# Two-layer graph kernel: adjacency loads of 2 MB on four semaphores in place of 1 MB on eight

## What was changed

One load now carries two chunks (2 MB read, 512 KB written): 4 loads a group in place of 8, 128 rows of twice the length. The semaphores adj_here are four instead of eight, one for each pair, and the waits of VectorE and TensorE go to the pair's. A load into the shared slot waits until both of its chunks have been split in the group ahead. The order of the loads among GpSimd's other work is the same.

```diff
--- before.py
+++ after.py
@@ -68,6 +68,8 @@
 HB = NJ // XH
 NT = 3
 KACT = 3
+LD = 2
+NLD = NCH // LD
 SUMS = (8, 16, 24)
 LATE = (NJ - NT * NB) // 4
 PAIRED = NB - 1
@@ -172,7 +174,7 @@
             return [sem(n) for n in names.split()]
 
         x_here = [sem(f"x_here{h}") for h in range(XH)]
-        adj_here = [sem(f"adj_here{c}") for c in range(NCH)]
+        adj_here = [sem(f"adj_here{q}") for q in range(NLD)]
 
         w_here, w0_here, a_here = sems("w_here w0_here a_here")
         consts, ident_made = sems("consts ident_made")
@@ -266,17 +268,18 @@
                 pool.wait_ge(ve_made, q + 1)
                 p.tensor_tensor(rs[:, r], ve[:, r], half[:, :], ALU.pow).then_inc(x_devs, 1)
 
-            def load(g, c, n, to):
+            def load(g, q, n, to):
+                w = LD * CH
                 if n:
-                    pool.wait_ge(adj_here[c], 16 * n)
-                pool.dma_start(to[:, c * CH:(c + 1) * CH].bitcast(F8),
-                               adj_in[g * P:(g + 1) * P, c * CH:(c + 1) * CH]).then_inc(adj_here[c], 16)
-
-            def load_adj(g, cs):
-                for c in cs:
+                    pool.wait_ge(adj_here[q], 16 * n)
+                pool.dma_start(to[:, q * w:(q + 1) * w].bitcast(F8),
+                               adj_in[g * P:(g + 1) * P, q * w:(q + 1) * w]).then_inc(adj_here[q], 16)
+
+            def load_adj(g, qs):
+                for q in qs:
                     if g > KEEP:
-                        pool.wait_ge(neg_made, (g - 1) * NCH + c + 1)
-                    load(g, c, g, M[:, slot(g, g >= KEEP):slot(g, g >= KEEP) + NJ * IG])
+                        pool.wait_ge(neg_made, (g - 1) * NCH + LD * q + LD)
+                    load(g, q, g, M[:, slot(g, g >= KEEP):slot(g, g >= KEEP) + NJ * IG])
 
             def deviations(g):
                 pool.wait_ge(var_made, g + 1)
@@ -308,14 +311,14 @@
             early = NT * NB
             for q in range(XQ):
                 x_deviations(q)
-                load_adj(0, (2 * q, 2 * q + 1))
+                load_adj(0, (q,))
             pool.wait_ge(x_devs, XQ)
             p.tensor_scalar(rsc[:, :], rs[:, :], SC, 0.0, ALU.mult, ALU.add).then_inc(rsc_made, 1)
             pool.wait_ge(less_max, 1)
             pool.wait_ge(si_made, 2)
             e_args(0, early)
-            load_adj(1, range(NCH))
-            load_adj(2, range(NCH))
+            load_adj(1, range(NLD))
+            load_adj(2, range(NLD))
             deviations(0)
             pool.wait_ge(si_late, 1)
             e_args(early, NJ)
@@ -328,18 +331,18 @@
             pool.dma_start(s_row[:, NT * IG:], s_dram[NT * IG:].partition_broadcast(P)).then_inc(row_here, 16)
             pool.wait_ge(lone_summed, 1)
             for g in range(1, KEEP - 1):
-                load_adj(g + 2, range(NCH))
+                load_adj(g + 2, range(NLD))
                 deviations(g)
             for g in range(KEEP - 1, NG - 2):
-                load_adj(g + 2, range(NCH // 2))
+                load_adj(g + 2, range(NLD // 2))
                 deviations(g)
-                load_adj(g + 2, range(NCH // 2, NCH))
+                load_adj(g + 2, range(NLD // 2, NLD))
             deviations(NG - 2)
             deviations(NG - 1)
             pool.wait_ge(block_summed, NG * NCH * NB)
             for m, g in enumerate(AGAIN):
-                for c in range(NCH):
-                    load(g, c, NG + m, again_of(m))
+                for q in range(NLD):
+                    load(g, q, NG + m, again_of(m))
 
 
         @block.scalar
@@ -593,7 +596,7 @@
             def split_pos(g, c, t, late=False):
                 o = (c % 2) * CH
                 m = M[:, ds(slot(g, late) + c * CH, CH)].bitcast(U32)
-                dve.wait_ge(adj_here[c], 16 * g + 16)
+                dve.wait_ge(adj_here[c // LD], 16 * g + 16)
                 dve.wait_ge(act_keys, t + 1)
                 if not (isinstance(t, int) and t < 2):
                     dve.wait_ge(block_summed, (t - 1) * NB)
@@ -944,8 +947,8 @@
                 g, b0, nb = ROUNDS[r]
                 if g in AGAIN:
                     src = again_of(g - KEEP)
-                    if j % CJ == 0:
-                        pe.wait_ge(adj_here[j // CJ], 16 * (NG + 1 + g - KEEP))
+                    if j % (LD * CJ) == 0:
+                        pe.wait_ge(adj_here[j // (LD * CJ)], 16 * (NG + 1 + g - KEEP))
                 else:
                     src = M[:, slot(g, g >= KEEP):slot(g, g >= KEEP) + NJ * IG]
                 if j == 0 and r >= 4:
```

## The computation

```python
h = jnp.maximum(_layernorm(x), 0.0)
# layer 0
h = h @ W0.T
s_i = h @ a[:F];  s_j = h @ a[F:]
e = leaky_relu(s_i[:, None] + s_j[None, :], negative_slope=0.2)
att = softmax(where(adj > 0, e, -9e15), axis=1)
x = x + att @ h
# layer 1
h = jnp.maximum(_layernorm(x), 0.0)
x = x + relu((adj * adj @ h) @ W1 + b1)
```

## Baseline

| | |
|---|---|
| median of 3 runs | 397.81 us |
| profiled execution, its own time | 397.56 us |
| span of the profile | 395.8 us |
| TensorE busy (matmul) | 382.2 us, 97% |
| VectorE busy | 226.0 us, 57% |
| ScalarE busy | 205.7 us, 52% |
| GpSimd busy | 74.9 us, 19% |
| software DMA queue: packets, MB | 11792, 22.30 |
| chunk load, median from issue to landing | 11.1 us |
| TensorE's granted clock | 1.00 |

### One profiled run, no edit

The page is one execution under the profiler, slowest core; times in us unless marked ns, Lnnn a source line. Parts: engine busy times, 40 slices in busy tenths (PEclk is TensorE's granted clock), DMA queues, the critical chain, the costliest instruction groups (busy, mean ns, idle before and its releaser), DMA issues.

```text
span 395.8 us, 8586 instructions
## 1 busy us (share of the span) xinstructions
PE 382.2 (97%) x3334; PEld 303.9 (77%) x3334; DVE 226.0 (57%) x731; ACT 205.7 (52%) x445; POOL 74.9 (19%) x141
## 2 busy tenths in 40 slices
PE   3899999999999999999999999999999999999996
PEld 2798888988988988988988988987544554554596
DVE  5767889897777777777777777775210310110112
ACT  4779998677668667668667668652110000000000
POOL 4953100038051060021131130020242000000000
PEclk9999999999999999999999999999999999999999
DMA  7999999003999969502859855000099992000000
GB/s 239 99 109 106 107 108 108 9 3 104 124 107 107 107 66 107 50 1 27 79 56 77 80 54 53 0 1 0 3 103 107 125 125 46 27 19 10 27 28 28
DMA packets 15127, 27.05 MB, mean 68 GB/s; under 512 B 1920, under 2 KB 2816, under 8 KB 14976
## 3 DMA queue, kind: packets, MB, share of 16 engines
q0 software_dynamic: 11792, 22.30, 55.4%
q1 hardware_dynamic: 3024, 4.39, 3.2%
q10 hardware_dynamic: 288, 0.07, 0.1%
HBM read 87.56 MB, written 2.11 MB: 227 GB/s over the span
## 4 chain that ended last, share of the span: by engine, by line
PE 86%; ACT 9%; POOL 2%; DVE 1%; DMA 1%; issue 0%; SPq 0%
PE aux L956 28%; PE acc L872 25%; PE aux L875 19%; ACT XAB L416 5%; PE acc L880 4%; PE acc L878 3%; ACT key L381 3%; PE acc L939 2%; PE aux L913 2%; DMA x<-x_dram 1%; PE aux L788 1%; PE aux L907 1%; POOL rs L267 1%; ACT M L355 1%; POOL M L272 1%; PE aux L818 1%
## 5 line engine op out<-in xcount | busy, mean ns | idle before, releaser
L872 PE MATMUL acc<-XAB,pos 128*128 128x258 f16 x1008 | 225.1, 273 | 1.4 <-DVE neg L608 1.4
L875 PE MATMUL aux<-XAB,neg 128*128 128x258 f16 x672 | 151.0, 272 | 0.0
L381 ACT ACTIVATE key<-s_now,bsj 128x512 fp8e4<-128x512 f32 x192 | 123.6, 710 | 31.5 <-DVE neg L608 30.2
L872 PEld LDWEIGHTS acc<-XAB,pos 128*128 128x128 fp8e4 x1008 | 98.3, 98 | 11.5 <-DVE neg L608 2.1
L956 PE MATMUL aux<-M,h 128*128 128x512 fp8e4 x384 | 84.2, 379 | 0.0
L880 PE MATMUL acc<-XAB,neg 128*128 128x129 f16 x336 | 74.9, 223 | 0.0
L878 PE MATMUL acc<-XAB,neg 128*128 128x129 f16 x336 | 73.7, 219 | 0.0
L875 PEld LDWEIGHTS aux<-XAB,neg 128*128 128x128 fp8e4 x672 | 65.4, 97 | 8.0
L956 PEld LDWEIGHTS aux<-M,h 128*128 128x128 f16 x384 | 37.5, 98 | 43.5
L601 DVE TENSOR_TENSOR pos<-M,key 128x512 uint32<-128x512 uint32 x64 | 44.2, 691 | 43.9 <-PE acc L880 29.0
L769 DVE TENSOR_TENSOR tt<-acc,b 128x128 f32<-128x128 f32 x32 | 7.2, 284 | 90.6 <-PE acc L939 90.6
(11 more groups left out here) (105 smaller groups left out, 311.8 us busy)
## 6 DMA issues: line engine op xcount, KB each, us to landing
M<-adj_dram POOLq DMA_DIRECT2D x64, 256.0 KB, 11.1
XAB<-adj_dram POOLq DMA_DIRECT2D x16, 256.0 KB, 19.7
x<-x_dram SPq DMA_DIRECT2D x8, 256.0 KB, 4.7
out_dram<-x SPq DMA_DIRECT2D x7, 256.0 KB, 2.0
s_row<-s_dram POOLq DMA_DIRECT2D x1, 1280.0 KB, 7.0
out_dram<-x SPq DMA_DIRECT2D x1, 128.0 KB, 1.8
out_dram<-x SPq DMA_DIRECT2D x2, 64.0 KB, 1.5
w<-w_dram ACTq DMA_DIRECT2D x1, 64.0 KB, 4.1
```

The source lines that it names most:

```text
L381: last = a(key[:, o + k * IG:o + (k + 1) * IG].bitcast(F8), s_now[:, :], ACT.Relu, bias=bsj[:, j:j + 1], scale=BIG, saturate=False)
L872: mm(acc[b][:, 0:2 * W], dp, XA[:, j, :, :].rearrange("p k w -> p (k w)"), start=first, stop=end, skip_group_check=True)
L875: last = mm(aux[b][:, 0:2 * W], dn, XB[:, j, :, :].rearrange("p k w -> p (k w)"), start=first, stop=end, skip_group_check=True)
```

## Expected

TensorE was taken to bound nearly the whole span (97% busy), leaving only the start-up to gain. Two quarters at 0.54 us of GpSimd issue time gave 397.8 - 1.1 = 396.7 us, range 396.2 to 397.9.

## On the chip

New time over old: 0.9974, so close to no change.

The kernel after took 396.61 us (median; 395.95 to 397.32), the kernel before 397.66 us beside it. The ratio is 0.9974, 95% interval 0.9966 to 0.9981: 1.05 us, or 0.26%, less.

A forecast was written before the change was run, and what follows sets the result against it.

The forecast's parts named there:

- a gain of 1.1 us: Start-up: each quarter of x loses 0.54 us of GpSimd issue time; two quarters stand ahead of ScalarE's release, 1.1 us earlier.
- The cost goes by the load, not by its bytes: GpSimd's issues: 2 MB costs what 1 MB does, as s_row's 558 ns suggested; if by bytes, 397.8 us (same: 0.26).
- ScalarE could follow: Start-up: ScalarE's second quarter starts at about 9.95 instead of 10.35, ends at 12.4; the third starts at about 12.6.
- The later arrival of a pair: Adjacency loads: waiting for both chunks costs nothing in group 0; later groups refill with some 30 us to spare.
- the strongest way to end slower: Load queue: double-length rows move at half rate at worst, groups 1 and 2 wait, about 405 us (slower: 0.06).
- the 20 us of GpSimd time saved: Later groups: the issues saved there lie on a GpSimd that is 19% busy; no gain was counted for them.

## Afterwards

### Why the prediction was right

The forecast was 396.7 us, from a gain of 1.1 us; measured were 396.61 us and a gain of 1.05 us (ratio 0.9974).

**The main cause** is the issue time of the adjacency loads on GpSimd, between the quarters of x. Before, GpSimd spent two issues after each quarter's deviations (1.30 us in the first quarter, 1.15 us in the others), and after the change one (0.75 us, then 0.61 us). Two quarters stand ahead of the means that release ScalarE's third relu, so these should come 2 x 0.54 = 1.08 us earlier; counted from the first x they came 1.07 us earlier, and the rest of the kernel is a chain that moved up with them. With group 0 alone put back to single chunks the kernel took 397.89 us, against 397.88 us for the kernel before; with group 0 alone in pairs it took 396.69 us. In the first of these two kernels, the 36 other loads stayed in pairs and gave nothing.

**The cost goes by the load, not by its bytes.** This was inferred ahead of the change from the issue of one load with much longer rows, 558 ns. It held over a factor of four in bytes: in group 0, half chunks took 557 ns each at the median, single chunks 1.15 us for two, and pairs 0.61 us for one. With four issues a quarter the kernel took 400.15 us, 2.27 us more than before, for 2 x 2 more issues of about 0.54 us on the chain. The counts agree: the queue's 11792 packets became 6032, so 40 loads fewer took 5760 packets away, 144 for each, with one row on each of 128 partitions whatever its length. The number of rows hardly matters either. In the kernel before, GpSimd also issues four stores of 4 KB with 32 rows each (L325), and an issue took 499 ns at the median, against 547 ns for a chunk's 128 rows (min, median, max in ns):

```profile
L325 POOL DMA_DIRECT2D s_dram<-si_squares x4: 496/499/613, 90.4 to 92.2; - x4
...
L272 POOL DMA_DIRECT2D M<-adj_dram x64: 527/547/754, 8.7 to 238.0; - x64
```

So nearly all of an issue is a fixed price. What it consists of, no run shows. The Trainium skill, DMA: Bandwidth & Descriptors, section SWDGE vs HWDGE vs iDMA, says that for a DMA issued from GpSimd a core of it computes the descriptors, the orders to the DMA engines, in software. By Perfetto Trace Analysis of the Trainium skill, section DMA Instruction — SWDGE (GPSIMD), the profiled end of such an instruction is the end of that work, not of the transfer. With this last the traces agree: the issue of a pair lasted 0.53 to 0.82 us, and the pair landed 7.3 us after it at the earliest.

**ScalarE could follow.** It was forecast to start its second quarter at about 9.95 and its third at 12.6 us. It started them at 9.76 and 12.58 us, with the first x 0.10 us earlier. The third still waited 0.39 us for GpSimd's means, so GpSimd sets the pace even now. But ScalarE is close behind: its second relu ends at 12.20 us, so fewer issues still could bring the third forward by 0.4 us at most, an estimate from these two numbers, though each issue left costs GpSimd 0.6 us.

**Only two of the four quarters count.** GpSimd was through with all four at 18.39 in place of 20.40 us, 2.0 us earlier, but the largest score was known only 1.45 us earlier. The operation behind the fourth quarter's loads, before and after:

```profile
20.40 0.22 POOL L313 TENSOR_SCALAR rsc<-rs 128x32 f32<-128x32 f32 x1
```

```profile
18.39 0.24 POOL L316 TENSOR_SCALAR rsc<-rs 128x32 f32<-128x32 f32 x1
```

The path to it goes from the third quarter over the turned scores to TensorE, which works in order; the fourth quarter joins with time to spare: VectorE had prepared the maxima at 21.52 us before and 19.94 us after, and TensorE came to them at 23.70 and 22.50 us.

**The later arrival of a pair costs nothing that could be measured.** With all loads single but every wait put to both chunks of a pair, the kernel took 397.70 us (ratio 0.9995, 0.9986 to 1.0005), so it costs 0.2 us at most. The loads land well before use: after the change group 1's last pair had landed at 51.49 us, before VectorE began group 0's last split at 57.11 us.

**Rows of double length don't slow the queue.** That they would was the strongest way to end slower. A pair landed every 4.87 us against 2.46 us for a chunk, and group 0's last load landed at 31.69 against 31.73 us. The 405 us forecast for a queue at half its rate came without its working, and no run had such a rate, so that number stays open.

**Nothing came from the 20 us of GpSimd time saved.** Busy time fell from 74.9 to 54.7 us, and 1.07 us of it was on the chain. From the first matmul behind group 0 to the end, both kernels take 334.8 us, TensorE-bound.

### What to carry to other kernels

In this kernel a load issued by GpSimd costs it about 0.55 us of its own time (0.75 us the first one), whatever the load carries (128 KB to 1.25 MB written). So where issues are interleaved with operations on the start-up's chain, join loads there, and count only the issues that stand ahead of the operation that releases the next engine. Joining loads elsewhere freed the engine and moved nothing. Ahead of such a change, check in the timeline when the last part of a joined load will have landed, and whether the engine that is released can start at once.

### What the runs showed of the hardware

The start-up's chain in the profile shortened by more than the issues explain: the largest score came 1.45 us earlier, of which 0.10 us is the first x, 1.07 us the issues, and 0.28 us lies in TensorE's part. It comes from the speed of its matmuls. Rows of the groups of TensorE in the start-up (line, shape, count, busy us, mean ns), first before:

```profile
L842 PE MATMUL aux<-tt,ones 128*128 128x128 f32 x2 | 0.6, 421 | 0.0
L846 PE MATMUL aux<-ident,s_cols 128*12 128x128 f32 x1 | 0.4, 421 | 0.0
```

and after:

```profile
L845 PE MATMUL aux<-tt,ones 128*128 128x128 f32 x2 | 0.4, 274 | 0.0
L849 PE MATMUL aux<-ident,s_cols 128*12 128x128 f32 x1 | 0.3, 272 | 0.0
```

The same two operations took 421 ns in one profile and 272 to 274 ns in the other. In every profile the float32 matmuls of this shape are slow at first and quick later. TensorE's timeline after the change shows two runs of 16 of them on either side of the step:

```profile
18.96 3.70 PE L791 MATMUL aux<-M,rs 128*128 128x128 f32 x16
...
22.83 1.95 PE L791 MATMUL aux<-M,rs 128*128 128x128 f32 x16
```

They start about 0.22 us apart in the first and 0.11 us apart in the second. The step falls at about 25.0 us before and 22.4 us after. TensorE had then been busy without a gap since 16.42 and 15.24 us, and the granted clock is written as 1.00 (the 2.4 GHz level) throughout. The step isn't tied to the change: with single chunks and pair waits, where the loads are issued as before, the first of the two operations took 278 ns, and with group 0 alone in pairs 402 ns. It moves the start-up by up to 0.28 us from one profile to another. The Trainium skill, TensorE: Matmul & The Clock Gate, Part 1, says that TensorE starts at 1.2 GHz, goes to 2.4 GHz once it has been active, and that the point of transition varies from run to run. That the starts come half as far apart fits it; the clock column of the profile doesn't show it, and no run here separated it from other causes.

The second such term is the first load of x, which landed 3.72 to 4.39 us after its issue in these six profiles. Two kernels whose ratios agree, the one after the change and the one with group 0 alone in pairs, have spans of 394.3 and 394.8 us: 0.24 us of that is the first x and 0.23 us the stage with these matmuls. That is why a gain of 1 us was read from differences along the chain and not from two spans.
